# Cross-attention with an FFN on one NeuronCore: value products for two key tiles at a time, the odd tile's narrow head groups on their own column tiles

## Chip, cores and metric

One NeuronCore of a Trainium2 (trn2) chip. The metric is the device time of one execution in microseconds, lower is better.

## What is computed

One block: a layer norm and cross-attention of 32 batches of 56 queries on 1500 context rows each, D = 128, 16 heads of 8 columns, then an FFN block with a small self-attention and 8 experts. The change touches the cross-attention alone:

```python
q = relu(layernorm(x) @ Wq + bq); k = relu(ctx @ Wk + bk); v = relu(ctx @ Wv + bv)
scores = einsum('bhqd,bhkd->bhqk', q, k) / sqrt(8)          # 16 heads, 56 x 1500
attn = softmax(scores, axis=-1)
y = einsum('bhqk,bhkd->bhqd', attn, v)
x = x + relu(y.reshape(B, S, 128) @ Wo + bo)
...
x = x + ffn(layernorm(x))
```

## The kernel before

**Tiling.** The context of a batch (1500 rows) is cut into three chunks of 500 (`CH`), a chunk into four key tiles of 125 rows (`TK`, `NT` = 4). There are 96 chunks (`NCH`). One step of the attention loop handles one chunk n for the scores; `steps` writes six steps (`PERIOD`, two batches) as the body of a hardware loop, after one shortened round (i = -1) that fills the pipeline. Each engine has its own program with steps in the same order, and they meet on semaphores. A step works on several chunks at once: keys (L715) for chunk n + 6, values (L725) for n + 5, maximum products (L683) for n + 4, scores (L666) and value products (L699) for n.

**Scores and softmax.** Keys and queries are cut into three bf16 parts each. The parts of a key chunk are stacked in `k_stack` by six DMAs, so that one bf16 product gives a score close to fp32. The stack comes about thus: TensorE's keys product into `bank_b`; two relus on ScalarE, `k32` and the first part of `kp` (L393, L397); three subtractions on GpSimd for the other parts (L337, L338, L341); SyncE's six DMAs `k_stack<-kp` (L256), then its load of a context chunk, `cT` (L237). `max_scores` (L683) multiplies the stack of chunk n + 4 in eight products, one per pair of heads, into two banks `m_bank` by turns; VectorE takes the maximum of each (L443, `pair_max`), and after a bank has been read TensorE may write it again. When all three chunks of a batch are through, `parts_of_max` (L561 to L567) cuts the negated maxima into three parts, `max_rows` (L744) turns them, and ScalarE writes them into `q_turn` (L405), so that scores come out of the product shifted. `scores` (L666) has two halves a tile in three banks `s_bank`, `exp` (L373) takes each half into `probs`.

**Value products.** `pv` (L699) multiplies the values of one key tile (stationary, `v_aug`, with a column of ones per group for the denominators) with the probabilities (moving, fp32). A product may not mix heads, so the 16 heads stand in six groups (`GROUPS`): four groups of three heads (25 stationary columns, 168 moving ones) on the four column tiles of 32, and two groups of two heads (17 and 112 columns) on column tiles 0 and 1, behind the first four. Everything accumulates over a batch in `y_bank`; `probs` has three slots, one per tile.

**Finish of a batch.** VectorE copies `y_bank` (`finish_a`, L451), `y_turn` (L759, L762) turns it with five transposes into `bank_b`, `finish_b` divides by the denominators, `y_back` (L771) turns it back, `out_proj` (L779) multiplies with Wo into `bank_b`, `finish_c` (L486 to L491) adds to x, and three small statistics follow. `values` on VectorE (L526, L530) applies the relu to the values of a chunk and writes `v_aug`.

**What sets the order.** Nothing plans it: the calls in `step` of each engine are the order, and an engine issues in that order. On TensorE a step is: scores 0, max 0, pv of the last tile of the chunk before, max 1, scores 1, out_proj, max 2, pv 0, max 3, keys, max 4, values, max 5, scores 2, y_turn, max 6, pv 1, max_rows, scores 3, max 7, pv 2, y_back. On VectorE values stand between the reductions 4 and 5. `y_turn`, `y_back` and VectorE's `finish_a` and `finish_b` run in steps with k % 3 = 0, `out_proj` and `finish_c` in those with k % 3 = 1, `parts_of_max` and `max_rows` in those with k % 3 = 2.

## Time and profile before

| | |
|---|---|
| median of 3 runs | 1140.92 us |
| the runs | 1139.56 to 1141.34 us |
| span of the profiled execution | 1139.0 us |
| TensorE busy | 1013.4 us, 89% |
| VectorE busy | 863.6 us, 76% |
| ScalarE busy | 591.0 us, 52% |
| GpSimd busy | 409.8 us, 36% |

The span runs from the first to the last instruction of one profiled execution and so lies a little below the time of that run; the runs shown are 0.6 to 2.3 us above this span. Busy shares are an average over three stages: a prologue of about 124 us (queries, first key stacks), the attention loop up to about 970 us, and the FFN block. The change works in the loop, so its stretches are read there. The columns of a row in order of time are: start in us, duration in us, engine, line of the kernel, operation, written tile <- read tiles, shapes (for a matmul rows * columns of the stationary side, then partitions x elements of the moving side), count, and in brackets the idle time before with what ended it. A row can merge several instructions. PE is TensorE, DVE VectorE, ACT ScalarE, POOL GpSimd, SPq the DMA queue of SyncE.

### The profile page before, as it was taken

The page shows a single profiled execution, that of the slowest core. Times are in us where ns is not written, and L with a number is a line of the kernel's source. Part 1 is how long each engine was busy: PE and PEld are TensorE (multiplying, and loading weights), DVE is VectorE, ACT ScalarE, POOL GpSimd, SP SyncE. Part 2 cuts the span into 40 slices and gives each one's busy share as a digit, 9 for nine tenths or more (in the row PEclk, how much of TensorE's full clock was granted, in tenths as well). Part 3 has the DMA queues.
Part 4 walks back from the last instruction along what each step waited for, and adds up shares of the span by engine and source line. Part 5 has one row for each costly group of instructions (what it writes and reads, how often), then busy time and mean ns, then how long its engine had stood idle before and what let it go on. Part 6 is the DMA issues. An engine that isn't in the chain of part 4 may idle for free. (4 is left out here: it accounts for less than half of the span.)

```text
span 1139.0 us, 31858 instructions
## 1 busy us (share of the span) xinstructions
PE 1013.4 (89%) x11130; PEld 689.9 (61%) x11130; DVE 863.6 (76%) x2029; ACT 591.0 (52%) x1169; POOL 409.8 (36%) x378
## 2 busy tenths in 40 slices
PE   1523899999999999999999999999999999488998
PEld 0311566666666666666666666666666666276665
DVE  7613677777777787778787877777877873888998
ACT  1200565666666656666665656666656566254221
POOL 6311444444444444444444444444444430201000
PEclk9755899999999999999999999999999999798999
DMA  3688787888788888888887788887888870000001
GB/s 79 73 100 102 114 117 114 117 116 114 108 120 113 116 113 113 114 117 114 115 116 108 113 117 114 115 116 109 118 113 116 113 103 5 21 2 1 22 21 32
DMA packets 109582, 107.23 MB, mean 94 GB/s; under 512 B 14281, under 2 KB 108617, under 8 KB 109545
## 3 DMA queue, kind: packets, MB, share of 16 engines
q1 hardware_dynamic: 109544, 106.74, 66.9%
q8 instruction: 23, 0.38, 0.2%
q14 instruction: 15, 0.11, 0.0%
HBM read 28.01 MB, written 0.92 MB: 25 GB/s over the span
## 5 line engine op out<-in xcount | busy, mean ns | idle before, releaser
L443 DVE TENSOR_REDUCE max_part<-m_bank 112x1 f32<-112x500 f32 x768 | 506.8, 674 | 188.3 <-PE m_bank L683 179.1
L373 ACT ACTIVATE probs<-s_bank 125x448 f32<-125x448 f32 x768 | 375.5, 541 | 191.5 <-PE s_bank L666 189.3
L683 PE MATMUL m_bank<-k_stack,q_max 96*112 96x500 bf16 x768 | 307.8, 404 | 39.5 <-DMA k_stack<-kp 21.1
L337 POOL TENSOR_TENSOR kp<-k,kp 128x500 bf16<-128x500 f32 x96 | 109.2, 1137 | 520.5 <-ACT kp L397 440.5
L699 PE MATMUL y_sum<-probs,v_aug 125*25 125x168 f32 (+1 forms) x4608 | 255.3, 296 | 0.2 <-ACT probs L373 0.2
L666 PEld LDWEIGHTS s_bank<-q_turn,k_stack 128*125 128x125 bf16 x3072 | 225.4, 138 | 44.0 <-issue 20.4
L666 PE MATMUL s_bank<-q_turn,k_stack 128*125 128x112 bf16 x3072 | 246.4, 223 | 1.1 <-ACT q_turn L405 0.6
L699 PEld LDWEIGHTS y_sum<-probs,v_aug 125*25 125x25 f32 (+1 forms) x4608 | 136.2, 100 | 104.9 <-issue 65.5
L683 PEld LDWEIGHTS m_bank<-k_stack,q_max 96*112 96x112 bf16 x768 | 100.4, 131 | 125.5 <-issue 57.5
L393 ACT ACTIVATE k<-bank_b,bk 128x500 f32<-128x500 f32 x96 | 65.1, 678 | 204.7 <-PE bank_b L715 204.7
L715 PE MATMUL bank_b<-cT,wk 128*128 128x500 f32 x192 | 101.2, 609 | 28.7 <-DMA cT<-in_ctx 28.7
L725 PEld LDWEIGHTS bank_a<-wv,cT 128*125 128x125 f32 x768 | 102.7, 193 | 28.1 <-issue 24.2
L341 POOL TENSOR_TENSOR kp<-k_res,kp 128x500 bf16<-128x500 f32 x96 | 109.4, 1139 | 7.5
L338 POOL TENSOR_TENSOR k_res<-k,kp 128x500 f32<-128x500 f32 x96 | 109.5, 1141 | 0.0
L725 PE MATMUL bank_a<-wv,cT 128*125 128x128 f32 x768 | 103.1, 278 | 0.0
L526 DVE TENSOR_TENSOR v_aug<-bank_a,neg_bv 125x384 f32<-125x384 f32 x96 | 53.4, 556 | 21.8 <-PE bank_a L725 21.5
L397 ACT ACTIVATE kp<-bank_b,bk 128x500 bf16<-128x500 f32 x96 | 64.4, 671 | 0.0
L715 PEld LDWEIGHTS bank_b<-cT,wk 128*128 128x128 f32 x192 | 37.6, 198 | 33.3 <-DMA cT<-in_ctx 30.2
L1290 ACT ACTIVATE th<-ff_bank 128x448 f32<-128x448 f32 x36 | 19.5, 544 | 62.9 <-PE ff_bank L1407 62.9
L1415 PEld LDWEIGHTS ff_bank<-w,hid 128*128 128x128 f32 x288 | 38.4, 195 | 17.0 <-issue 16.8
L1415 PE MATMUL ff_bank<-w,hid 128*128 128x128 f32 x288 | 39.0, 280 | 3.0 <-DVE x L1187 3.0
L1187 DVE SCALAR_TENSOR_TENSOR x<-ff_bank,comb_e,x 128x128 f32<-128x128 f32 x144 | 40.1, 341 | 0.4 <-PE ff_bank L1415 0.3
(173 smaller groups left out, 809.1 us busy)
## 6 DMA issues: line engine op xcount, KB each, us to landing
k_stack<-kp SPq DMA_DIRECT2D x576, 125.0 KB, 4.6
cT<-in_ctx SPq DMA_DIRECT2D x96, 250.0 KB, 5.0
q_stack<-qp SPq DMA_DIRECT2D x12, 210.0 KB
w<-in_W SPq DMA_DIRECT2D x27, 64.0 KB, 2.0
k_stack<-k_stack SPq DMA_DIRECT2D x5, 250.0 KB, 22.9
out<-x SPq DMA_DIRECT2D x8, 112.0 KB
x<-in_x SPq DMA_DIRECT2D x2, 336.0 KB
x<-in_x SPq DMA_DIRECT2D x2, 112.0 KB
```

What stands on the lines that cost most here:

```text
L337: g.tensor_tensor(kp[:, k % 3, 1, :], k32[:, k % 2, :], kp[:, k % 3, 0, :], ALU.subtract)
L338: g.tensor_tensor(k_res[:, :], k32[:, k % 2, :], kp[:, k % 3, 0, :], ALU.subtract)\
L341: g.tensor_tensor(kp[:, k % 3, 2, :], k_res[:, :], kp[:, k % 3, 1, :], ALU.subtract)\
L373: a.activation(probs[0:TK, (NT * k + tile) % 3, HALF * half:HALF * (half + 1)], s_bank[j % 3][0:TK, 0:HALF], ACT.Exp, scale=SCALE).then_in ...
L393: a.activation(k32[:, k % 2, :], bank_b[:, 0:CH], ACT.Relu, bias=t.bk[:, 0:1])
L443: v.tensor_reduce(max_part[:, kk // CPB % 2, pair, kk % CPB:kk % CPB + 1], m_bank[pair % 2][0:PQ, 0:CH], AX_X, ALU.max).then_inc(max_read, 1)
L666: m = pe.matmul(s_bank[j % 3][0:TK, PQ * p:PQ * (p + 1)], t.k_stack[:, k % PERIOD, g, TK * tile:TK * (tile + 1)], t.q_turn[:, k // 3 % 2, ...
L683: pe.matmul(m_bank[pair % 2][0:PQ, 0:CH], q_max[:, kk // CPB % 2, PQ * pair:PQ * (pair + 1)], t.k_stack[0:ROWS, kk % PERIOD, pair, :], sta ...
L699: m = pe.matmul(y_bank[32 * col_tile:32 * col_tile + wd, col:col + SQ * cnt], t.v_aug[:, k % PERIOD, tile, vcol:vcol + wd], probs[0:TK, (N ...
L715: pe.matmul(bank_b[:, 0:CH], t.wk[:, :], cT[:, k % 3, :], start=True, stop=True).then_inc(keys_done, 1)
L725: m = pe.matmul(bank_a[0:TK, D * tile:D * (tile + 1)], cT[:, kk % 3, TK * tile:TK * (tile + 1)], t.wv[:, :], start=True, stop=True)
L1415: m = pe.matmul(down_bank[k % 2][:, D * n:D * n + D], hid[:, k % 3, 2 * n:2 * n + 2, :].rearrange("p n q -> p (n q)"), w2[:, k // G, :], s ...
```

## The change

- `pv` handles two tiles at a time, a duo: the four wide groups of the even tile, the four of the odd one, then the two narrow groups of both, those of the odd tile on column tiles 2 and 3. It runs twice a step instead of four times, with a semaphore count of 2 a chunk instead of 4.
- The narrow sums of even and odd tiles now stand in different rows of `y_bank`. `y_turn` adds them by a product with `fold` (two halves of the identity added up) in place of the last two transposes.
- `probs` has four slots. ScalarE waits for `pv_done` at tiles 0 and 2.
- TensorE's step is: scores 0, max 0, the second duo of the chunk before, max 1, scores 1, out_proj, max 2, keys, max 3, scores 2, max 4, first duo, max 5, y_turn, max_rows, scores 3, max 6, values, max 7, y_back.
- On VectorE `values` moves from before reduction 5 to between reductions 6 and 7. The waits that guard `bank_a` are changed to fit.

```diff
--- before.py
+++ after.py
@@ -45,8 +45,8 @@
 EPS_LN, EPS_RMS = 1e-5, 1e-6
 
 
-GROUPS = [(0, 3, 0, 0, 0), (3, 3, 1, 0, 25), (6, 3, 2, 0, 50), (9, 3, 3, 0, 75),
-          (12, 2, 0, 3 * SQ, 100), (14, 2, 1, 3 * SQ, 117)]
+WIDE = [(0, 0, 0), (3, 1, 25), (6, 2, 50), (9, 3, 75)]
+NARROW = [(12, 0, 100), (14, 1, 117)]
 VW = 134
 YW = 5 * SQ
 OUT_COL = 128
@@ -107,7 +107,7 @@
         k32 = sb("k32", [D, 2, CH])
         k_res = sb("k_res", [D, CH])
         kp = sb("kp", [D, 3, 3, CH], BF16)
-        probs = sb("probs", [128, 3, H * SQ])
+        probs = sb("probs", [128, NT, H * SQ])
         q_max = sb("q_max", [ROWS, 2, HP * PQ], BF16)
         max_part = sb("max_part", [PQ, 2, HP, CPB])
         neg_max = sb("neg_max", [PQ, HP])
@@ -117,6 +117,7 @@
         y_rec = sb("y_rec", [SQ, H])
         yn = sb("yn", [128, D])
         ynT = sb("ynT", [D, SQ])
+        fold = sb("fold", [128, 64])
         o_tmp = sb("o_tmp", [128, D])
         x_new = sb("x_new", [128, D])
         x_stats = sb("x_stats", [128, 6])
@@ -368,9 +369,9 @@
                 if there(n):
                     j = 2 * NT * k + 2 * tile + half
                     a.wait_ge(scores_done, 2 * NT * n + 2 * tile + half + 1)
-                    if half == 0:
-                        wait(a, pv_done, NT * n + tile - 2)
-                    a.activation(probs[0:TK, (NT * k + tile) % 3, HALF * half:HALF * (half + 1)],
+                    if half == 0 and tile % 2 == 0:
+                        wait(a, pv_done, 2 * n + tile // 2 - 1)
+                    a.activation(probs[0:TK, tile, HALF * half:HALF * (half + 1)],
                                  s_bank[j % 3][0:TK, 0:HALF], ACT.Exp, scale=SCALE).then_inc(probs_ready, 1)
 
             def turn_back(i, k):
@@ -447,7 +448,7 @@
 
                 b = 2 * i + k // 3 - 1
                 if k % 3 == 0 and there(b, B):
-                    v.wait_ge(pv_done, NT * CPB * (b + 1))
+                    v.wait_ge(pv_done, 2 * CPB * (b + 1))
                     v.tensor_copy(y_raw[:, :], y_bank[:, 0:YW]).then_inc(y_ready, 1)
 
             def finish_b(i, k):
@@ -519,7 +520,7 @@
                 n, kk = at(i, k + 5), k + 5
                 if there(n):
                     v.wait_ge(vals_done, n + 1)
-                    wait(v, pv_done, NT * (n - 5))
+                    wait(v, pv_done, 2 * (n - 5))
                     va = t.v_aug[:, kk % PERIOD, :, :]
                     pv = bank_a[0:TK, :].rearrange("p (t c) -> p t c", t=NT)
 
@@ -544,10 +545,10 @@
                 statistics_b(i, k)
                 pair_max(i, k, 4)
                 statistics_c(i, k)
-                values(i, k)
                 pair_max(i, k, 5)
                 finish_b(i, k)
                 pair_max(i, k, 6)
+                values(i, k)
                 pair_max(i, k, 7)
 
             def parts_of_max(i, k):
@@ -583,6 +584,7 @@
             v.memset(t.mv[:, :, :], 0.0)
             v.wait_ge(ident, 1)
             v.tensor_copy(t.ident_b[:, :], t.ident[:, :])
+            v.tensor_tensor(fold[:, :], t.ident[:, 0:64], t.ident[:, 64:128], ALU.add)
 
             def statistics(r):
                 for n in range(PAIRS)[r]:
@@ -683,23 +685,30 @@
                 pe.matmul(m_bank[pair % 2][0:PQ, 0:CH], q_max[:, kk // CPB % 2, PQ * pair:PQ * (pair + 1)],
                           t.k_stack[0:ROWS, kk % PERIOD, pair, :], start=True, stop=True).then_inc(maxs_done, 1)
 
-            def pv(i, k, tile):
+            def pv(i, k, duo):
 
                 n = at(i, k)
                 if not there(n):
                     return
-                first, last = k % 3 == 0 and tile == 0, k % 3 == 2 and tile == NT - 1
+                first, last = k % 3 == 0 and duo == 0, k % 3 == 2 and duo == 1
                 if first:
                     wait(pe, y_ready, 2 * i + k // 3)
-                if tile == 0:
+                if duo == 0:
                     pe.wait_ge(v_ready, n + 1)
-                pe.wait_ge(probs_ready, 2 * NT * n + 2 * tile + 2)
-                for head, cnt, col_tile, col, vcol in GROUPS:
-                    wd = DK * cnt + 1
-                    m = pe.matmul(y_bank[32 * col_tile:32 * col_tile + wd, col:col + SQ * cnt],
-                                  t.v_aug[:, k % PERIOD, tile, vcol:vcol + wd],
-                                  probs[0:TK, (NT * k + tile) % 3, SQ * head:SQ * (head + cnt)],
-                                  start=first and col == 0, stop=last, skip_group_check=True)
+                pe.wait_ge(probs_ready, 2 * NT * n + 4 * duo + 4)
+                for tile in (2 * duo, 2 * duo + 1):
+                    for head, col_tile, vcol in WIDE:
+                        pe.matmul(y_bank[32 * col_tile:32 * col_tile + 25, 0:3 * SQ],
+                                  t.v_aug[:, k % PERIOD, tile, vcol:vcol + 25],
+                                  probs[0:TK, tile, SQ * head:SQ * (head + 3)],
+                                  start=first and tile == 0, stop=last, skip_group_check=True)
+                for odd in range(2):
+                    tile = 2 * duo + odd
+                    for head, col_tile, vcol in NARROW:
+                        r = 32 * (2 * odd + col_tile)
+                        m = pe.matmul(y_bank[r:r + 17, 3 * SQ:5 * SQ], t.v_aug[:, k % PERIOD, tile, vcol:vcol + 17],
+                                      probs[0:TK, tile, SQ * head:SQ * (head + 2)],
+                                      start=False, stop=last, skip_group_check=True)
                 m.then_inc(pv_done, 1)
 
             def keys(i, k):
@@ -719,8 +728,8 @@
                 if not there(n):
                     return
                 wait(pe, v_ready, n)
-                if k % 3 == 0:
-                    wait(pe, shift_ready, 2 * (2 * i + k // 3) + 1)
+                if k % 3 == 2:
+                    wait(pe, shift_ready, 2 * (2 * i + (k + 1) // 3) + 1)
                 for tile in range(NT):
                     m = pe.matmul(bank_a[0:TK, D * tile:D * (tile + 1)], cT[:, kk % 3, TK * tile:TK * (tile + 1)],
                                   t.wv[:, :], start=True, stop=True)
@@ -737,7 +746,7 @@
                     pe.wait_ge(o_ready, b - 1)
                 for half, bank in enumerate((bank_a, bank_b)):
                     if half == 0:
-                        pe.wait_ge(v_ready, min_chunk(n + 6))
+                        pe.wait_ge(v_ready, min_chunk(n + 5))
                     else:
                         pe.wait_ge(k1_ready, min_chunk(n + 7))
                     for p in range(4):
@@ -757,10 +766,12 @@
                 pe.wait_ge(k1_ready, min_chunk(at(i, k + 7)))
 
                 pe.transpose(bank_b[:, 0:128], y_raw[:, 0:128], t.ident[:, :])
-                for j in range(1, 5):
-                    rows, col = (128, 128 * j) if j < 3 else (64, 3 * 128 + 64 * (j - 3))
-                    m = pe.transpose(bank_b[0:SQ, col:col + rows], y_raw[0:rows, SQ * j:SQ * (j + 1)],
-                                     t.ident[0:rows, 0:rows])
+                for j in range(1, 3):
+                    pe.transpose(bank_b[0:SQ, 128 * j:128 * j + 128], y_raw[:, SQ * j:SQ * (j + 1)], t.ident[:, :])
+                for j in range(3, 5):
+                    col = 3 * 128 + 64 * (j - 3)
+                    m = pe.matmul(bank_b[0:SQ, col:col + 64], y_raw[:, SQ * j:SQ * (j + 1)], fold[:, :], start=True,
+                                  stop=True)
                 m.then_inc(y_turned, 1)
 
             def y_back(i, k):
@@ -783,25 +794,23 @@
 
                 scores(i, k, 0)
                 max_scores(i, k, 0)
-                pv(i if k else i - 1, k - 1 if k else PERIOD - 1, 3)
+                pv(i if k else i - 1, k - 1 if k else PERIOD - 1, 1)
                 max_scores(i, k, 1)
                 scores(i, k, 1)
                 out_proj(i, k)
                 max_scores(i, k, 2)
+                keys(i, k)
+                max_scores(i, k, 3)
+                scores(i, k, 2)
+                max_scores(i, k, 4)
                 pv(i, k, 0)
-                max_scores(i, k, 3)
-                keys(i, k)
-                max_scores(i, k, 4)
-                values(i, k)
                 max_scores(i, k, 5)
-                scores(i, k, 2)
                 y_turn(i, k)
-                max_scores(i, k, 6)
-                pv(i, k, 1)
                 max_rows(i, k)
                 scores(i, k, 3)
+                max_scores(i, k, 6)
+                values(i, k)
                 max_scores(i, k, 7)
-                pv(i, k, 2)
                 y_back(i, k)
 
             pe.wait_ge(ident, 1)
@@ -829,7 +838,7 @@
             for c in range(1, G):
                 queries(c)
             steps(pe, step)
-            pv(NCH // PERIOD - 1, PERIOD - 1, 3)
+            pv(NCH // PERIOD - 1, PERIOD - 1, 1)
             y_turn(NCH // PERIOD, 0)
             y_back(NCH // PERIOD, 0)
             out_proj(NCH // PERIOD, 1)
```

On TensorE, in the loop, the stretch from the scores of tile 0 to the keys product, before (y_sum is `y_bank`, bank_b<-cT,wk the keys product, m_bank a maximum product):

```order
L666 MATMUL s_bank<-q_turn,k_stack 125x112 x8
L683 MATMUL m_bank<-k_stack,q_max 112x500
L699 MATMUL y_sum<-probs,v_aug 25x168 x4
L699 MATMUL y_sum<-probs,v_aug 17x112 x2
L683 MATMUL m_bank<-k_stack,q_max 112x500
L666 MATMUL s_bank<-q_turn,k_stack 125x112 x8
L683 MATMUL m_bank<-k_stack,q_max 112x500
L699 MATMUL y_sum<-probs,v_aug 25x168 x4
L699 MATMUL y_sum<-probs,v_aug 17x112 x2
L683 MATMUL m_bank<-k_stack,q_max 112x500
L715 MATMUL bank_b<-cT,wk 128x500
```

and now:

```order
L668 MATMUL s_bank<-q_turn,k_stack 125x112 x8
L685 MATMUL m_bank<-k_stack,q_max 112x500
L701 MATMUL y_sum<-probs,v_aug 25x168 x8
L709 MATMUL y_sum<-probs,v_aug 17x112 x4
L685 MATMUL m_bank<-k_stack,q_max 112x500
L668 MATMUL s_bank<-q_turn,k_stack 125x112 x8
L685 MATMUL m_bank<-k_stack,q_max 112x500
L724 MATMUL bank_b<-cT,wk 128x500
```

Ahead of keys stood two groups of value products and four maximum products; now there are one duo, with the last two tiles of the chunk before, and three maximum products.

On VectorE, in a step with k % 3 = 1, around the values of a chunk (v_aug), before:

```order
L516 COPY mv<-mv_new 56x2
L521 REGISTER_ALU
L65 REGISTER_ALU
L526 TENSOR_TENSOR v_aug<-bank_a,neg_bv 125x4x4x24
L530 TENSOR_TENSOR v_aug<-bank_a,neg_bv 125x4x2x16
L442 REGISTER_ALU
L443 TENSOR_REDUCE max_part<-m_bank 112x1
L442 REGISTER_ALU
L443 TENSOR_REDUCE max_part<-m_bank 112x1
```

and now:

```order
L517 COPY mv<-mv_new 56x2
L443 REGISTER_ALU
L444 TENSOR_REDUCE max_part<-m_bank 112x1
L443 REGISTER_ALU
L444 TENSOR_REDUCE max_part<-m_bank 112x1
L522 REGISTER_ALU
L65 REGISTER_ALU
L527 TENSOR_TENSOR v_aug<-bank_a,neg_bv 125x4x4x24
L531 TENSOR_TENSOR v_aug<-bank_a,neg_bv 125x4x2x16
L443 REGISTER_ALU
L444 TENSOR_REDUCE max_part<-m_bank 112x1
```

The values stand two reductions later, directly ahead of the last one of the step.

## Rows read from the trace of the kernel before

**Rows 1.** Windows by stage: each engine's busy us (count), PEclk, DMA share, GB/s.

```profile
0.00:123.90 123.90, 44.12 (x126) 23.54 (x127) 58.43 (x120) 17.24 (x30) 39.69 (x32) 0.68 0.68 90
123.90:939.30 815.40, 801.20 (x9387) 546.72 (x9385) 645.28 (x1474) 500.93 (x1000) 356.75 (x331) 1.00 0.82 114
```

**Rows 2.** Order of time on PE, one step of the loop.

```profile
464.86 0.38 PE L683 MATMUL m_bank<-k_stack,q_max 96*112 96x500 bf16 x1
465.17 0.67 PE L699 MATMUL y_sum<-probs,v_aug 125*25 125x168 f32 x12
465.77 0.42 PE L683 MATMUL m_bank<-k_stack,q_max 96*112 96x500 bf16 x1
466.02 0.62 PE L666 MATMUL s_bank<-q_turn,k_stack 128*125 128x112 bf16 x8
466.47 0.38 PE L683 MATMUL m_bank<-k_stack,q_max 96*112 96x500 bf16 x1
...
467.63 1.00 PE L715 MATMUL bank_b<-cT,wk 128*128 128x500 f32 x2
468.47 0.38 PE L683 MATMUL m_bank<-k_stack,q_max 96*112 96x500 bf16 x1
468.69 1.04 PE L725 MATMUL bank_a<-wv,cT 128*125 128x128 f32 x8
...
473.26 0.38 PE L683 MATMUL m_bank<-k_stack,q_max 96*112 96x500 bf16 x1
```

**Rows 3.** Order of time on PE, narrow windows: passes of one pv.

```profile
463.76 0.34 PE L699 MATMUL y_sum<-probs,v_aug 125*25 125x168 f32 x4
...
463.92 0.41 PE L699 MATMUL y_sum<-probs,v_aug 125*25 125x168 f32 x6
...
464.06 0.36 PE L699 MATMUL y_sum<-probs,v_aug 125*17 125x112 f32 x4
...
464.16 0.27 PE L699 MATMUL y_sum<-probs,v_aug 125*17 125x112 f32 x2
...
464.36 0.67 PE L666 MATMUL s_bank<-q_turn,k_stack 128*125 128x112 bf16 x8
```

**Rows 4.** SyncE's DMA issues, landing of the sixth (us), PE's m0.

```profile
473.52 0.55 SPq L256 DMA_DIRECT2D k_stack<-kp  x1
...
476.69 0.60 SPq L256 DMA_DIRECT2D k_stack<-kp  x1
...
k_stack<-kp SPq DMA_DIRECT2D x1, 125.0 KB, 5.2
...
482.26 0.38 PE L683 MATMUL m_bank<-k_stack,q_max 96*112 96x500 bf16 x1
```

**Rows 5.** Order of time on PE near the loop's end.

```profile
924.85 1.00 PE L715 MATMUL bank_b<-cT,wk 128*128 128x500 f32 x2
...
939.30 0.42 PE L683 MATMUL m_bank<-k_stack,q_max 96*112 96x500 bf16 x1 [0.33 <-DMA k_stack<-kp]
```

**Rows 6.** Waits of PE, 300 to 925 us: total us, times, longest.

```profile
PE m_bank L683 <- DVE max_part L443: 10.0, 24, 0.7
```

**Rows 7.** Order of time, out_proj on PE and its reader on DVE.

```profile
483.97 0.43 PE L779 MATMUL bank_b<-wo,ynT 128*56 128x128 f32 x2
484.32 0.42 PE L683 MATMUL m_bank<-k_stack,q_max 96*112 96x500 bf16 x1
...
484.43 0.28 DVE L486 TENSOR_TENSOR o_tmp<-bank_b,const_row 56x128 f32<-56x128 f32 x1
```

**Rows 8.** Order of time on DVE, same step as rows 2.

```profile
464.68 0.18 DVE L561 TENSOR_REDUCE max_cut<-max_part 112x8 bf16<-112x24 f32 x1
...
465.40 2.17 DVE L443 TENSOR_REDUCE max_part<-m_bank 112x1 f32<-112x500 f32 x3
...
469.86 0.56 DVE L526 TENSOR_TENSOR v_aug<-bank_a,neg_bv 125x384 f32<-125x384 f32 x1 [0.29 <-PE bank_a L725]
...
470.53 1.25 DVE L443 TENSOR_REDUCE max_part<-m_bank 112x1 f32<-112x500 f32 x2
```

## Prediction, before the changed kernel was run

> **What bounds the kernel now.** I read the windows by stage first, then the order of time on TensorE (PE) in one step of the loop, then the waits, then the path of one key stack from PE round to PE.
>
> The attention loop is the place: 815.4 us of the span, granted clock 1.00, PE busy 801.2 us of it, VectorE (DVE) 645.3 us, the DMA engines at 0.82 [rows 1]. It holds 91 steps, from the first maximum product of step 0 to that of step 91 (at 939.30, [rows 5]), so a step takes 815.4 / 91 = 8.96 us. A step is one context chunk. I call its eight maximum products m0 to m7, its four score groups s0 to s3, and the value products pv. In the step from 464.86 to 473.26 (8.40 us) PE starts each group as the one before it drains [rows 2]. The next step, which also turns y, takes 482.26 - 473.26 = 9.00 us [rows 2, 4]. PE waits for DVE 24 times between 300 and 925 us, 10.0 us in all, and for no other engine or DMA [rows 6]. So PE's own work sets the pace.
>
> Something stands right behind it. The keys product of step k starts a chain: two relus on ScalarE, the cut into three bf16 parts on GpSimd, six DMAs into the stack, then m0 of step k+2. In [rows 2, 4] keys start at 467.63, SyncE issues the first DMA at 473.52 and the sixth at 476.69, and that one lands 5.2 us later, at 481.89. The m0 that needs it starts at 482.26. The chain takes 14.26 us and has 0.37 us to spare. Once in the trace PE really waits for it: keys at 924.85, m0 at 939.30, 14.45 us [rows 5].
>
> **The change, part by part.**
>
> *Value products.* A tile is now four passes: wide, wide, narrow, narrow (each fp32 product runs twice). They start at 463.76, 463.92, 464.06 and 464.16, and the next group starts at 464.36 [rows 3]: 0.16 + 0.14 + 0.10 + 0.20 = 0.60 us. The last narrow pass costs 0.10 more than the first; I read that as PE emptying before it goes back to full-width weights. The way in costs the same: m0 to pv is 0.31 us, a maximum product to the values product 0.22 [rows 2]. A duo has four wide passes (0.16 + 3 x 0.14) and two narrow ones (0.10 + 0.20): 0.88 us. Two tiles cost 1.20, plus a second way in (0.09) and the 0.03 by which a product is longer behind pv (0.25 against 0.22, [rows 2]): 1.32. A duo saves 0.44 us, a step 0.88. The number of matmul instructions is unchanged; 4 narrow ones run at once in place of 2.
>
> Do four narrow ones at once keep the pitch of two? The trace has four wide ones at once over 168 columns at 0.14 us, and two narrow ones over 112 at 0.10: 0.8 to 0.9 ns a column either way. So four cost no more than two, and I take 0.10. The other end is no gain from packing, 0.20 more a duo. The Trainium skill speaks against the full gain (TensorE: Matmul & The Clock Gate, Measured speedup vs the span model): it has three column tiles at 2.38 times one, not 3. By that rule the two narrow passes would take 0.05 us more a duo, and my forecast would rise by about 2 us; the equal cost per column in the rows does not bear it out.
>
> *Order on PE.* Before keys a step now has m0, a duo, m1, s1, m2: 0.31 + 0.88 + 0.25 + 0.45 + 0.22 = 2.11 us from m0, against 467.63 - 464.86 = 2.77 [rows 2]. The shift rows (max_rows), which slipped between wide and narrow passes of pv, now stand alone once in three steps: bounded by 0 and by eight score products of the same 112 columns with a way in and out (0.45 + 0.20), I take 0.3 more than now, so 0.1 a step. The fold matmuls replace two transposes with products of the same columns: under 0.1 us in three steps, nothing.
>
> PE's own step is then 8.96 - 0.88 + 0.10 = 8.18 us if the old waits stay.
>
> *The chain.* m0 of step k+2 can't start before keys of step k plus the chain. So two steps take at least chain + (m0 to keys). With 14.4 us (between 14.26 and 14.45) and 2.11 that is 8.25 us a step, already over PE's 8.18. Before it was (14.4 + 2.77) / 2 = 8.59, under 8.96, and therefore hidden. What lies between m0 and keys now costs half its size in every step:
> - In one step of three out_proj stands there, 0.35 us from its start to the next product's [rows 7]. Keys then wait for DVE to have read bank_b. DVE starts that 0.46 us after out_proj and takes 0.28 [rows 7]; only m2 (0.22) stands between, where before pv and m3 did too. Ready 0.74 after out_proj starts, keys could go at 0.57: I take a wait of 0.20.
> - In one step of three DVE does the parts of the maximum ahead of m0's reduction. DVE's values now stand ahead of m7's reduction. They start 1.17 us after PE's values product (468.69 to 469.86, [rows 2, 8]), so 0.30 after m7, and take 0.67; m7's reduction 0.68; the parts 0.72 [rows 8]; m0's reduction 0.68. That is 3.05 after m7 starts. m2 needs it, and PE would be there at 0.22 + 0.45 + 1.89 = 2.56, later by what m0 waited for the stack. I take 0.3 and bound it by 0 and 1.0.
>
> Mean between m0 and keys: 2.11 + (0.35 + 0.20 + 0.30) / 3 = 2.39. Step: (14.4 + 2.39) / 2 = 8.40 us, and 8.19 to 8.73 with the low and high ends (14.26 and 2.11; 14.45 and 3.0).
>
> *ScalarE.* It is busy 500.9 of 815.4 us [rows 1], and keys that come 0.66 us earlier should find it free. Four slots: an exponential of tiles 0 and 1 waits for the duo 0 of the chunk before, one of tiles 2 and 3 for its duo 1, issued before m1; both are long done. The cost is nothing; were ScalarE late, its relus would lengthen the chain us for us.
>
> *Queues.* SyncE and GpSimd keep their order. SyncE issues the next context chunk behind the sixth stack DMA; its user, keys of the next step, comes over 2 us after the stack is due, so it stays hidden.
>
> *Prologue and drain.* The prologue (123.9 us, [rows 1]) has neither scores nor values products and waits for its DMAs; nothing. In the last four steps maxima and keys are gone, so PE saves up to 0.88 in each; the last duo is longer than the last tile by 0.3. I take 3 us.
>
> **Sum.** 91 x (8.96 - 8.40) = 51, and 3 of the drain: 54 us. The profiled span is 1139.0 us, the median of the three runs 1140.9. Launch and end lie between them, so I take the span less 54 (1085) plus 2: **1087 us**.
>
> **Rivals.**
> - *A, the chain sets the step*: 1087 us. For it: only 0.37 us of air now, and a gain of 0.88 a step that must pass through it twice.
> - *B, the chain shortens and PE stays the bound.* If a DMA lands sooner because the queue is emptier, PE's 8.18 holds: 91 x 0.78 + 3 = 74 us, which gives 1067 us. Against it: bytes, issues and their spacing are the same.
> - *C, DVE falls behind.* It was busy 645.3 of 815.4 us [rows 1], 79%, and would be 84%. If PE waits 0.7 us more for it between m0 and keys, a step is 8.75, and the time 1119; with half of that, 1103 us.
> - *D, the four narrow products don't run at once*: 0.2 us more in the duo ahead of keys, 0.1 a step, so 1096 us.
> - *E, slower: PE's clock falls.* PE now pauses in every step for the stack. In the prologue, where PE was busy 44.1 us of 123.9, the granted clock averaged 0.68 [rows 1], so part of it was at 1.2 GHz. A step there would take PE twice its 7.9 us, 7.5 us above 8.40. With 0.56 us gained per step, it is slower than before once more than 7% of the steps run so; at 15% the time is about 1189. Against it: the 24 pauses of up to 0.7 us [rows 6] left the loop at 1.00 [rows 1]. The Trainium skill (TensorE: Matmul & The Clock Gate, HAM oscillation) tells of a kernel whose wait for a DMA before each tile sent the clock down every time; by that rule a step bound by its DMA is where this would begin. Its waits were of several microseconds; here they are not.
>
> **Chances.** A 0.62, B 0.10, C 0.17, D 0.05, E 0.06. A measurement of this kernel can tell about 0.2% from no change. A to D are all faster; C would have to add over 1 us a step to reach the old time, and I give that 0.01: faster 0.93, same 0.02, slower 0.05. The range goes from B (less 2) to between the two values of C: 1065 to 1113 us.
>
> **What the profile will show.** Steps of 8.4 us from m0 to m0; pv groups with 16 wide and 8 narrow instructions, about 0.88 us from start to next start, twice a step; PE waiting for k_stack DMAs before m0 in most steps, some 0.2 to 0.5 us each, where before there was none; DMA share up from 0.82 to about 0.87; keys 2.1 us behind m0 in the plain step. It is wrong if m0 never waits for a DMA (B), if PE waits mostly for DVE (C), if a duo takes over 1 us (D), or if the loop's clock is under 1.00 (E).

## Result and profile after

The changed kernel takes 1110.1 us (median of 4 runs, 1108.1 to 1110.9), the kernel before 1140.6 us (median of 4, 1139.6 to 1141.3). The ratio is 0.973, with a 95% interval of 0.972 to 0.974. The forecast was 1087 us with a range of 1065 to 1113. The forecast gave 54 us of gain and 30.5 came; the direction and the range held.

The span fell from 1139.0 to 1107.4 us. Windows by stage of the changed kernel (they answer to [rows 1]: busy us and counts of PE, PEld, DVE, ACT, POOL, then granted clock, DMA share, GB/s):

```profile
0.00:124.90 124.90, 44.17 (x126) 23.79 (x127) 57.72 (x121) 18.12 (x31) 39.94 (x32) 0.66 0.67 89
124.90:204.02 79.12, 73.72 (x904) 53.35 (x904) 61.33 (x134) 49.19 (x100) 35.52 (x33) 0.97 0.80 118
124.90:907.30 782.40, 751.72 (x9433) 543.03 (x9432) 637.63 (x1475) 489.81 (x998) 355.72 (x331) 1.00 0.86 119
```

The loop's 91 steps take 782.4 us in place of 815.4: 8.60 us a step in place of 8.96. That is 33.0 us. The prologue is 1 us longer (124.9 against 123.9), and what follows the loop is as long as before (200.1 against 199.7 us). The DMA share rose from 0.82 to 0.86; about 0.87 was forecast. In its first nine steps the loop gained next to nothing. They end at 204.02, and at 203.80 before:

```profile
123.90:203.80 79.90, 77.76 (x915) 53.23 (x913) 62.37 (x133) 50.08 (x99) 35.42 (x33) 1.00 0.79 117
```

79.1 against 79.9 us. From there on a step takes 703.3 / 82 = 8.58 us against 735.5 / 82 = 8.97.

Waits of PE in the changed kernel, 300 to 900 us (they answer to [rows 6]):

```profile
PE m_bank L685 <- DMA k_stack<-kp: 10.9, 24, 0.5
PE m_bank L685 <- DVE max_part L444: 5.9, 24, 0.3
```

Before, PE never waited for a stack DMA there; now it does, up to 0.5 us at a time. That is what the prediction calls the chain, and what is called the path from here on: from the keys product over relus, cut and DMAs to the m0 of two steps later. The order of time on PE, one step and what belongs to it (answers to [rows 2, 4, 7]; 513.77 and 522.05 are m0 of neighbouring steps, 539.44 is m0 two steps behind 522.05):

```profile
513.77 0.41 PE L685 MATMUL m_bank<-k_stack,q_max 96*112 96x500 bf16 x1 [0.45 <-DMA k_stack<-kp]
514.11 0.77 PE L701 MATMUL y_sum<-probs,v_aug 125*25 125x168 f32 x16
514.70 0.37 PE L709 MATMUL y_sum<-probs,v_aug 125*17 125x112 f32 x8
515.00 0.42 PE L685 MATMUL m_bank<-k_stack,q_max 96*112 96x500 bf16 x1
515.26 0.62 PE L668 MATMUL s_bank<-q_turn,k_stack 128*125 128x112 bf16 x8
515.71 0.38 PE L685 MATMUL m_bank<-k_stack,q_max 96*112 96x500 bf16 x1
515.93 1.00 PE L724 MATMUL bank_b<-cT,wk 128*128 128x500 f32 x2
...
518.89 0.27 PE L768 MATMUL bank_b<-ident,y_raw 128*128 128x128 f32 x1
519.01 0.38 PE L770 MATMUL bank_b<-ident,y_raw 128*56 128x128 f32 x2
519.32 0.43 PE L773 MATMUL bank_b<-fold,y_raw 128*56 128x64 f32 x4
519.68 0.67 PE L668 MATMUL s_bank<-q_turn,k_stack 128*125 128x112 bf16 x8
...
522.05 0.38 PE L685 MATMUL m_bank<-k_stack,q_max 96*112 96x500 bf16 x1
...
523.51 0.62 PE L668 MATMUL s_bank<-q_turn,k_stack 128*125 128x112 bf16 x8
524.05 0.42 PE L790 MATMUL bank_b<-wo,ynT 128*56 128x128 f32 x2
524.41 0.42 PE L685 MATMUL m_bank<-k_stack,q_max 96*112 96x500 bf16 x1
524.95 1.08 PE L724 MATMUL bank_b<-cT,wk 128*128 128x500 f32 x2
...
539.44 0.41 PE L685 MATMUL m_bank<-k_stack,q_max 96*112 96x500 bf16 x1 [0.49 <-DMA k_stack<-kp]
```

- The duo runs from 514.11 to the next product at 515.00: 0.89 us, forecast 0.88. One group now has 8 narrow instructions where the groups of the kernel before had 4.
- Keys start 515.93 - 513.77 = 2.16 us behind m0 in this plain step, forecast 2.11.
- In the step with out_proj keys start 524.95 - 522.05 = 2.90 us behind m0; the prediction's terms gave 2.66.
- Keys at 524.95 lead to m0 at 539.44, 14.49 us later, with PE idle 0.49 us before it. Forecast: 14.4.
- The step from 513.77 to 522.05, with the turn of y in it, takes 8.28 us, and its end did not wait.
- The step from 530.37 to 539.44, with the parts of the maximum in it, takes 9.07 us and ends in the wait for the stack.

### The profile page after: what moved, and what is told of

Its sections match the earlier page's. It is cut to its first block and busy times, and to the rows that moved or that the text cites. A ratio compares the mean times of both kernels' runs of the same rounds, so it can differ in the third digit from the quotient of the medians.

```text
span 1107.4 us, 31740 instructions
## 1 busy us (share of the span) xinstructions
PE 961.3 (87%) x11194; PEld 685.6 (62%) x11194; DVE 855.8 (77%) x2030; ACT 580.3 (52%) x1169; POOL 409.0 (37%) x378
## 5 line engine op out<-in xcount | busy, mean ns | idle before, releaser
L668 PEld LDWEIGHTS s_bank<-q_turn,k_stack 128*125 128x125 bf16 x3072 | 232.9, 139 | 58.7 <-issue 18.6
L668 PE MATMUL s_bank<-q_turn,k_stack 128*125 128x112 bf16 x3072 | 242.6, 222 | 1.1 <-ACT probs L374 0.7
L701 PE MATMUL y_sum<-probs,v_aug 125*25 125x168 f32 x3072 | 148.2, 311 | 1.1 <-ACT probs L374 0.8
L724 PE MATMUL bank_b<-cT,wk 128*128 128x500 f32 x192 | 103.9, 623 | 35.2 <-DMA cT<-in_ctx 31.6
L701 PEld LDWEIGHTS y_sum<-probs,v_aug 125*25 125x25 f32 x3072 | 75.7, 103 | 49.8 <-issue 36.8
L709 PE MATMUL y_sum<-probs,v_aug 125*17 125x112 f32 x1536 | 72.0, 259 | 0.0
L724 PEld LDWEIGHTS bank_b<-cT,wk 128*128 128x128 f32 x192 | 34.9, 197 | 46.2 <-DMA cT<-in_ctx 31.7
L709 PEld LDWEIGHTS y_sum<-probs,v_aug 125*17 125x17 f32 x1536 | 45.3, 98 | 8.3
```

The costliest lines, as they stand in the source:

```text
L668: m = pe.matmul(s_bank[j % 3][0:TK, PQ * p:PQ * (p + 1)], t.k_stack[:, k % PERIOD, g, TK * tile:TK * (tile + 1)], t.q_turn[:, k // 3 % 2, ...
L701: pe.matmul(y_bank[32 * col_tile:32 * col_tile + 25, 0:3 * SQ], t.v_aug[:, k % PERIOD, tile, vcol:vcol + 25], probs[0:TK, tile, SQ * head: ...
L709: m = pe.matmul(y_bank[r:r + 17, 3 * SQ:5 * SQ], t.v_aug[:, k % PERIOD, tile, vcol:vcol + 17], probs[0:TK, tile, SQ * head:SQ * (head + 2) ...
L724: pe.matmul(bank_b[:, 0:CH], t.wk[:, :], cT[:, k % 3, :], start=True, stop=True).then_inc(keys_done, 1)
```

## Experiments

Theory A is the prediction's throughout: the path, and the stretch from m0 to keys, set the step.

### The path made shorter, in both kernels

```diff
                     wait(sp, scores_done, 2 * NT * (n - 5))
-                    sp.wait_ge(kcut_ready, n + 1)
                     for s in range(NSLOT):
+                        sp.wait_ge((k1_ready, k2_ready, kcut_ready)[K_PART[s]], n + 1)
                         sp.dma_start(t.k_stack[16 * s:16 * s + 16, (k + 5) % PERIOD, :, :],
...
-                    g.tensor_tensor(kp[:, k % 3, 1, :], k32[:, k % 2, :], kp[:, k % 3, 0, :], ALU.subtract)
+                    g.tensor_tensor(kp[:, k % 3, 1, :], k32[:, k % 2, :], kp[:, k % 3, 0, :], ALU.subtract)\
+                        .then_inc(k2_ready, 1)
```

The first hunk is SyncE's, the second GpSimd's; `k2_ready` is a new semaphore. In the changed kernel:

> The changed kernel, but SyncE issues the three DMAs of the first bf16 part as soon as ScalarE has written it, the two of the second part when GpSimd has, and the sixth last; nothing else changes. Theory A (the path from keys over relus, cut and DMAs to the maximum product of two steps later sets the step of the changed kernel): the first issue then waits for the scores of the step, about 3.5 us behind keys in place of 5.9, so the path shrinks from 14.45 to about 12.2 us and the bound falls to (12.2 + 2.56) / 2 = 7.4 us a step. TensorE's own work takes over at about 8.0 to 8.1 us a step (8.28 measured in steps that already do not wait, and those have the turn of y in them): 1110 - 91 x 0.5 = 1060 to 1072 us, and the waits for k_stack before m0 are gone. Rival C (VectorE sets the step): 1105 to 1112 us, no change. Mixed: VectorE takes over soon behind the path: 1075 to 1090 us.

In the kernel before:

> The kernel before with the same earlier DMA issues. Theory A: there the path had 0.4 to 0.6 us of air in most steps, so TensorE's work keeps the pace: 1133 to 1140 us (one step in six and the first ones of the loop stood at the path's end, worth 1 to 6 us). Rival (issuing earlier helps whatever the order, since DMAs or queues were the limit): the same 40 to 50 us as in the changed kernel, about 1095 us.

Measured: 1084.7 us in the changed kernel, 25.5 us less; 1137.4 us in the kernel before, 3.3 us less than the 1140.8 beside it (ratio 0.9965, interval 0.995 to 0.998). The same edit is worth almost eight times as much where the change had been made. That is what a path that was hidden and then came to light does. The 3.3 us have a place too: in the kernel before, one step in six already ended on the path (keys at 485.52, m0 at 499.94, 14.42 us), though its trace marks no wait there. That step took 9.00 us and takes 8.79 with the earlier DMAs, and 15 such steps make 3 us. The gain stopped short of the 1060 to 1072 of the pure case, and the profile of the changed kernel with the earlier DMAs shows at what. Waits of PE, 300 to 850 us:

```profile
PE m_bank L687 <- DVE max_part L446: 11.0, 22, 0.6
```

Order of time on PE, m2 and keys of the out_proj step, and m2 of the next step:

```profile
485.34 0.42 PE L687 MATMUL m_bank<-k_stack,q_max 96*112 96x500 bf16 x1
485.89 1.08 PE L726 MATMUL bank_b<-cT,wk 128*128 128x500 f32 x2
...
493.77 0.42 PE L687 MATMUL m_bank<-k_stack,q_max 96*112 96x500 bf16 x1 [0.55 <-DVE max_part L446]
```

The loop as one window:

```profile
125.20:883.20 758.00, 739.48 (x9432) 538.39 (x9431) 629.86 (x1473) 489.79 (x998) 356.31 (x331) 1.00 0.88 122
```

No wait for a DMA is left there. What is left are waits for VectorE: at m2 of the step with the parts of the maximum (0.55 us at 493.77), and one before keys of the out_proj step, whose start at 485.89 comes 0.55 us behind m2's where a keys product otherwise comes 0.22 behind. So VectorE's waits had stood behind the path as the path had stood behind PE. Rival C was no rival but the next in line. The loop is 758.0 / 91 = 8.33 us a step.

### Keys later, same work

```diff
-                keys(i, k)
+                scores(i, k, 2)
                 max_scores(i, k, 3)
-                scores(i, k, 2)
+                keys(i, k)
                 max_scores(i, k, 4)
```

> The changed kernel, but TensorE issues the scores of tile 2 and one maximum product before keys instead of behind: the same work in another order, keys 0.67 us later behind m0. Theory A: each step grows by half of that, 0.33 us, less where a step was bound by TensorE: 1110 + 91 x 0.28 to 0.33 = 1134 to 1140 us. Rivals by which the sum of work or VectorE sets the step: 1108 to 1113 us.

Measured: 1127.3 us, 17.2 more, for the same instructions in another order. The rivals by which sums of work set the step fall. The amount is below the 24 to 30 expected: a miss in size. Waits of PE, 300 to 900 us:

```profile
PE m_bank L685 <- DMA k_stack<-kp: 14.1, 38, 0.5
```

The loop as one window:

```profile
123.40:924.60 801.20, 774.21 (x9433) 542.03 (x9432) 646.34 (x1475) 486.81 (x1000) 355.67 (x331) 1.00 0.84 116
```

PE waits for the stack 38 times and for VectorE never. The later keys took in the two waits that stood ahead of them: keys stand 3.00, 3.3 and 3.1 us behind m0 in the three kinds of step (2.16, 2.90 and 2.6 in the changed kernel), 0.58 more on average in place of 0.67. And one step in three had not been bound by the path to begin with; more on that below. In this kernel all of them are: half of a path of 14.5 us and a mean stretch of 3.1 us is 8.8 us, and the loop's 801.2 / 91 is 8.80.

### Four narrow products at once, or two

```diff
-                        r = 32 * (2 * odd + col_tile)
+                        r = 32 * col_tile
```

with the turn of y as in the kernel before (not shown: the last two products of `y_turn` are transposes again).

> The changed kernel with duos and the new order, but the narrow groups of the odd tile again on column tiles 0 and 1, so that two run at once and not four, and y turned with five transposes as before. A duo should take 0.2 us longer (two more narrow passes of 0.10). Theory A: one duo lies between m0 and keys, so a step bound by the path grows by 0.1 us, one bound by TensorE by 0.4: 1120 to 1126 us. If TensorE's work set every step: 1110 + 91 x 0.4 = 1146 us. If packing four at once gains nothing on the chip: 1110 us.

Measured: 1118.4 us, 8.3 more; a little under the 10 to 16 more of theory A, and far from the 36 if TensorE's work set every step. In order of time on PE, a duo and the product behind it:

```profile
516.40 0.77 PE L701 MATMUL y_sum<-probs,v_aug 125*25 125x168 f32 x16
516.99 0.55 PE L709 MATMUL y_sum<-probs,v_aug 125*17 125x112 f32 x8
517.47 0.42 PE L685 MATMUL m_bank<-k_stack,q_max 96*112 96x500 bf16 x1
```

The duo takes 517.47 - 516.40 = 1.07 us against 0.89, so four at once do save the 0.2 us that the pitch of the passes promised. How much of it arrives is read behind the first nine steps: there a step takes 713.9 / 82 = 8.71 us against 8.58, so 0.13 us arrive of the 0.36 that two duos cost PE. (The turn of y by transposes gives 0.13 us back in one step of three.) The nine steps before them were 1.2 us shorter than in the changed kernel, at a granted clock of 1.00 against 0.97, so the profiled spans differ by 9.7 us (1117.1 against 1107.4), the medians by 8.3. PE's waits for the stack shrink from 10.9 us to 2.9:

```profile
PE m_bank L685 <- DMA k_stack<-kp: 2.9, 17, 0.2
```

Rival D falls.

### Keys soon, in the kernel before

```diff
+                keys(i, k)
+                max_scores(i, k, 3)
                 pv(i, k, 0)
-                max_scores(i, k, 3)
-                keys(i, k)
                 max_scores(i, k, 4)
```

> The kernel before with keys directly behind the maximum product 2, as in the change: the first tile's value products and one maximum product go behind keys. No duos, no packing. Theory A: keys stand 0.9 us nearer to m0, but the path had air already and TensorE's work is the same: 1132 to 1140 us. Rival (the new place of keys brings the gain of the change by itself): 1110 to 1120 us. Where out_proj stands ahead, keys now wait about 0.3 us for VectorE in one step of three, which could take back up to 10 us.

Measured: 1127.7 us, 12.9 less than the 1140.6 beside it. I had expected nothing, and the reason for it is not the path. The trace shows no wait of PE at all between 300 and 900 us. In the kernel before VectorE had kept it 10.0 us there in 24 waits [rows 6], which is some 14 us over the loop. The loop as one window:

```profile
124.20:926.70 802.50, 797.17 (x9385) 535.73 (x9383) 637.31 (x1474) 500.04 (x999) 356.30 (x331) 1.00 0.83 116
```

802.5 / 91 = 8.82 us a step, with PE busy 797.2 us. So a gain of about 13 us lay in the order alone, and the waits for VectorE that went account for it. Part of the changed kernel's gain may be of this kind; no run separates it there.

### The two waits on VectorE

Parts of the maximum behind m0's reduction, in the changed kernel and in the one with the earlier DMAs:

```diff
-                parts_of_max(i, k)
                 pair_max(i, k, 0)
+                parts_of_max(i, k)
```

> The changed kernel with VectorE's parts of the maximum behind the reduction of m0 in place of ahead of it. It takes the wait of 0.23 us at m2 (and what m0's own wait hides of it) out of one step in three. Theory A: m0 to keys falls from 2.61 to 2.16 us in that step, so the mean step by 0.45 / 6 = 0.07 us, 7 us: 1102 to 1106 us. If VectorE's total work set the step: 1110 us, no change.

> The kernel with the earlier DMA issues, and the parts of the maximum behind the reduction of m0. With the path out of the way, TensorE should be the bound plus its two waits, 0.55 us at m2 in one step of three (longest wait left, on VectorE) and 0.33 before keys in another. Theory: the first goes in full, 30 x 0.6 = 17 us: 1084.7 - 17 = 1066 to 1071 us. If VectorE is short of time in general, the wait comes back at a later product: 1078 to 1085 us.

Measured: 1108.5 us in the changed kernel, 1.6 less, with 7 expected: a miss. 1064.2 us with the earlier DMAs, 20.4 less, where 17 less and 1066 to 1071 us were expected. The same edit is worth 20 us in one kernel and under 2 in the other, which is hardly more than the spread of the runs. One half of the reason stands in the changed kernel's trace, in SyncE's sixth DMA for the stack of the m0 at 522.05 (a step with k % 3 = 1) and its landing:

```profile
516.40 0.60 SPq L257 DMA_DIRECT2D k_stack<-kp  x1
```

```profile
k_stack<-kp SPq DMA_DIRECT2D x1, 125.0 KB, 5.1
```

It lands at 521.5, and m0 starts 0.55 us later. PE is late there, not the path. And this m0 is the one to which keys of the step with the parts (two steps earlier) lead. That stretch had air, and nobody waited for it.

The other half stands in the trace of the changed kernel with the parts moved. Waits of PE, 300 to 900 us, and in order of time on PE keys of an out_proj step and the m0 that they lead to:

```profile
PE m_bank L685 <- DVE max_part L444: 16.7, 19, 0.9
PE m_bank L685 <- DMA k_stack<-kp: 4.6, 5, 1.0
```

```profile
499.51 1.08 PE L724 MATMUL bank_b<-cT,wk 128*128 128x500 f32 x2
...
514.03 0.41 PE L685 MATMUL m_bank<-k_stack,q_max 96*112 96x500 bf16 x1 [0.85 <-DVE max_part L444]
```

The wait of 0.23 us at m2 is gone, and the wait at m0, one step in three, has grown from 0.45 to 0.85 us: the time saved was spent waiting for the same stack. The profile puts most of these waits down to VectorE, but m0 needs only VectorE's reduction of m6, which ended at 512.35. The sixth DMA was issued at 508.7 and landed 5.2 us later, at 513.9, and the path is 514.03 - 499.51 = 14.52 us as before.

Then out_proj ahead of the scores of tile 1, in both:

```diff
+                out_proj(i, k)
                 scores(i, k, 1)
-                out_proj(i, k)
```

> As the run before, and out_proj issued ahead of the scores of tile 1, so that VectorE has read bank_b when keys come. The wait of 0.33 us before keys goes in one step of three: 10 us less than the run before, 1056 to 1061 us. If out_proj there has to wait for ScalarE's copy of the turned y, or the wait was not real, 1066 to 1071 us.

> The changed kernel with out_proj ahead of the scores of tile 1, nothing else. In the changed kernel's trace two steps of three end on the path and the third (the one with the turn of y) on TensorE's own work, so three steps last one path, started by keys of the out_proj step (2.90 + 14.45 us), plus one TensorE step (8.28 us). The parts of the maximum stand on neither, which is why moving them gave only 1.6 us. The wait before keys of the out_proj step does: with the earlier DMAs the same move brought m0 to keys from 2.90 to between 2.67 and 2.81 us. Theory of the cycle: (0.1 to 0.23) / 3 a step, 3 to 7 us: 1103 to 1107 us. If the mean over all m0-to-keys stretches counted, as in the prediction, and not this one alone: half of that, 1107 to 1108.5 us. If the work of VectorE or TensorE set the steps: 1110 us.

Measured: 1103.9 us in the changed kernel alone, 6.2 less, in the 3 to 7 expected from the cycle and outside the 1.6 to 3 of the mean. Here keys of the out_proj step come 2.67 and 2.81 us behind m0 in the two batches of the loop's body. Its 5 runs spread over 3 us, and against the kernel before, measured beside each, the move is worth 8 us and not 6, so the size is rougher than its sign; six steps in its trace (484.98 to 536.04) take 8.51 us each against 8.57 (488.02 to 539.44), which is 5 us over the loop. Waits of PE, 300 to 900 us:

```profile
PE m_bank L685 <- DMA k_stack<-kp: 15.6, 47, 0.5
PE m_bank L685 <- DVE max_part L444: 0.8, 5, 0.2
```

47 waits for the stack in place of 24, and hardly one for VectorE: the path's share grows as the others go.

With all three edits the kernel takes 1061.2 us, 3.0 less than without the last. That is a miss, with 10 expected (1061.2 lies at the edge of the 1056 to 1061 only because the run before it had gained more than was thought): the move brings keys from 2.90 us behind m0 only to 2.67 and 2.81, since PE's gaps around out_proj grow and in one of two batches some of the wait stays. Its ratio to the kernel before is 0.929, interval 0.927 to 0.931. This is the fastest of all. Its loop:

```profile
125.60:859.40 733.80, 732.46 (x9434) 532.16 (x9432) 622.99 (x1473) 489.50 (x998) 355.96 (x331) 1.00 0.91 126
```

733.8 / 91 = 8.06 us a step, PE busy 732.5 us of it and no wait between 300 and 850 us. It stands beside the 8.82 us of the kernel before with keys soon, where PE did not wait either: what duos and packing save in PE's own work is about 0.76 us a step. The two kernels also differ in the turn of y, in out_proj's place and in VectorE's order, so this is an estimate. Forecast: 0.88 less 0.10.

## Why the prediction was right, and where it was off

**The duo** was right: 0.89 us against 0.88, all four narrow products at once, and about 0.76 us a step of PE's own work against 0.78.

**The path takes over** was right, and shown four ways: it waits where none waited; shortening it gains 25.5 us here and 3.3 before; delaying keys costs 17.2; and of the 0.36 us a step that packing saves PE only 0.13 arrive, which is what the cycle below gives (0.23 us in the step with the turn of y and 0.17 between m0 and keys of the out_proj step, once in three steps).

**The size of the step** was off, 8.58 against 8.40 us from the tenth step on, which is 14.5 us. The prediction took the mean of three m0-to-keys stretches and added half of it. But path and PE alternate. Two steps of three end on the path and one on PE's own work. The first of the two paths starts at keys of the step with the turn of y and ends at 530.37 (515.93 + 14.44), and behind it PE still has time to wait 0.49 us. So the second one counts, and three steps last

- from m0 of the out_proj step to its keys, 2.90 us (the terms gave 2.66),
- the path, 14.49 us (14.4),
- and the step with the turn of y on PE, 8.28 us (9.00 - 0.88 = 8.12 from [rows 2, 4]),

25.67 / 3 = 8.56 us. With the prediction's own terms the cycle gives 25.18 / 3 = 8.39, so here the mean and the cycle happened to agree; that was luck. The terms missed by 0.24 + 0.09 + 0.16 = 0.49 us, 0.16 a step. Where the mean does fail is in telling which term counts: the stretch with the parts of the maximum (forecast 0.30, measured 2.61 - 2.16 = 0.45, in no cycle) against that with out_proj, as the two moves showed.

What went into the 0.24: out_proj starts 0.54 us behind the scores ahead of it and not 0.45, and VectorE's read of bank_b, in order of time on DVE,

```profile
524.52 0.28 DVE L487 TENSOR_TENSOR o_tmp<-bank_b,const_row 56x128 f32<-56x128 f32 x1
```

ends at 524.80, keys start at 524.95. So 0.15 us pass between the end of the reader and the start of the waiting product; the sum had none for it.

What went into the 0.16: "the fold matmuls replace two transposes with products of the same columns ... nothing". The turn of y takes 519.68 - 518.89 = 0.79 us after, and before:

```profile
478.63 0.29 PE L759 MATMUL bank_b<-ident,y_raw 128*128 128x128 f32 x1
478.76 0.61 PE L762 MATMUL bank_b<-ident,y_raw 128*56 128x128 f32 x4
479.29 0.42 PE L683 MATMUL m_bank<-k_stack,q_max 96*112 96x500 bf16 x1
```

479.29 - 478.63 = 0.66. The turn was 1 + 4 instructions and is now 1 + 2 + 4: a transpose runs one pass and an fp32 product two. This step is PE's, so the 0.13 us count in full, once in three.

**The first steps.** The sum gave all 91 steps the same gain. The first nine gained 0.8 us where 9 x 0.56 = 5 were due; they are 3.5 us longer than 9 x 8.40. PE waits for the stack there as well, in one place for 2.15 us. In the kernel before that wait was 0.75 us, so the path was the bound at this place before the change too. In order of time on PE, before and after:

```profile
141.17 0.42 PE L683 MATMUL m_bank<-k_stack,q_max 96*112 96x500 bf16 x1 [0.75 <-DMA k_stack<-kp]
```

```profile
141.66 0.42 PE L685 MATMUL m_bank<-k_stack,q_max 96*112 96x500 bf16 x1 [2.15 <-DMA k_stack<-kp]
...
144.29 1.87 PE L724 MATMUL bank_b<-cT,wk 128*128 128x500 f32 x2
145.95 0.62 PE L685 MATMUL m_bank<-k_stack,q_max 96*112 96x500 bf16 x1
```

Keys to the next product take 145.95 - 144.29 = 1.66 us here and 0.84 us at 515.93: after the wait TensorE's clock had fallen to the lower of its two levels (1.2 and 2.4 GHz). The window around it has a mean granted clock of 0.83, where the kernel before has 1.00:

```profile
140.00:150.00 10.00, 8.34 (x92) 5.58 (x93) 5.19 (x13) 4.42 (x10) 3.24 (x4) 0.83 0.92 129
```

The products from 143.15 to 146.98 take 1.65 us longer than the same ones from 515.26. So about half of the 3.5 us is the clock. Why that path took 15.02 us (keys at 126.64) and not 14.4 is open.

**The drain**, forecast 3 us, gave none (what follows the loop is 0.4 us longer). In its steps the duo waits for ScalarE (order of time on PE in the changed kernel):

```profile
933.48 0.44 PE L668 MATMUL s_bank<-q_turn,k_stack 128*125 128x112 bf16 x4 [0.17 <-ACT probs L374]
...
936.40 0.77 PE L701 MATMUL y_sum<-probs,v_aug 125*25 125x168 f32 x16 [0.84 <-ACT probs L374]
```

With two scores groups in a row and the values products behind, ScalarE's exponentials alternate with PE where they had overlapped a tile at a time. The work saved on PE turned into waiting. No run tested this.

**The rivals.** B (the path shortens by itself) did not happen: 14.49 us against 14.45. C in the form given did not: PE waits 5.9 us for VectorE from 300 to 900 us. E happened once and small: behind the wait of 2.15 us at the start of the loop, for about 1.6 us of loss. A shorter part at the lower level, from 125 to 130 us (0.88), continues that of the prologue. From 204.02 us to the loop's end the granted clock is 1.00; from 300 us on the waits for the stack are of up to 0.5 us. The rule of the Trainium skill (TensorE: Matmul & The Clock Gate, HAM oscillation), by which a kernel's waits for its DMAs sent the clock down every time, agrees with that one wait of 2.15 us and did not come to bear on the waits of up to 0.5 us.

Added up: 3.5 in the first nine steps, 14.5 in the others, 3.4 behind the loop and 1.0 in the prologue are the 22.4 us between the span that was forecast (1085) and the one measured (1107.4).

## What to carry to other kernels

When PE's work in a software pipeline is cut, add up the longest path that runs from a step to a later step and divide by the number of steps between; the gain ends where that quotient begins, however much work was saved. Then write down, for each kind of step in the period, who it ends on: only the stretches on that cycle are worth an edit, and the same edit was worth 20 us on it and 1.6 off it. Here, issuing DMAs as soon as each part of their source was written bought almost as much as the whole change.

## What the runs showed of the hardware

- A product that waited for VectorE started 0.15 us after the reader's end (524.80 to 524.95 in the changed kernel).
- In the kernel before, VectorE's copy of 56 x 2 numbers (L516) took 0.87 us in one batch of the loop's body and 0.15 in the other. Order of time on VectorE and on GpSimd in the slow case:

```profile
461.13 0.87 DVE L516 COPY mv<-mv_new 56x2 f32 x1
```

```profile
460.84 1.14 POOL L337 TENSOR_TENSOR kp<-k,kp 128x500 bf16<-128x500 f32 x1 [5.09 <-ACT kp L397]
```

The copy starts while GpSimd's subtraction runs and ends with it (462.00 and 461.98). The eleven traces agree, from 300 to 900 us: every copy with a GpSimd instruction running at its start ends 0.01 to 0.04 us behind that instruction, however long it had to go (0.70 and 0.29 us with keys soon, 1.03 and 0.59 with keys late), and every copy with none beside it takes 0.15 to 0.17 us. So the copy waits for GpSimd. The Trainium skill has a rule that fits (SBUF — State Buffer, SBUF: two separate sides): VectorE in its two-port modes and GpSimd share a pair of ports that one of them holds for a whole instruction. The order of keys soon did not bring the copies out of GpSimd's way (0.70 + 0.29 us in two batches against 0.87 + 0.15), so this is not where its 13 us came from.
- Four column tiles at once cost per column what two do: the two narrow passes take 0.30 us from their start to the next product (514.70 to 515.00) with four products of 112 columns at once, and took 0.10 + 0.20 with two. By an estimate from the Trainium skill's figure for three column tiles (TensorE: Matmul & The Clock Gate, Measured speedup vs the span model) the duo would have been 0.05 us longer; it took 0.89 us where that would give 0.93.
